# Two-layer gated cross-attention in float32: odd TensorE jobs moved into the shared PSUM bank pairs, a third bank for scores

## What was changed

Odd jobs no longer have a bank of their own: those of place 1, too, use the first bank of the next pair, and so wait for the eviction of the job two before them, and are waited for in the same way. Bank 7 becomes a third bank for the `S` jobs, `sumT` and `back`. A feed-forward tile is one job (one bias matmul and four matmuls of 512 columns, one tanh of 512 columns) in place of two jobs of 256. For queries, ScalarE now copies the bank twice, to the place of the high part (rounded) and to that of the low part (whole), and GpSimd subtracts in place; VectorE has no part in it. A `qT` may stand in either place of a slot, with no other `qT` in that slot or its neighbours.

```diff
--- before.py
+++ after.py
@@ -128,9 +128,11 @@
         at = self.claim_dve(slot, "stats", kind, ph, t)
         self.put(self.pool, at + 1, "rstd", kind, ph, t)
         at = self.claim_dve(at + 1, "norm", kind, ph, t) + 1
-        while any((k, 1) in self.x and self.x[k, 1][0] == "qT" for k in (at - 1, at + 1)) or (at, 1) in self.x:
+        while any(self.x.get((s, k), "-")[0] == "qT" for s in (at - 1, at, at + 1) for k in (0, 1)) or (
+                (at, 0) in self.x and (at, 1) in self.x):
             at += 1
-        self.claim_x(at, ("qT", ph, t), (1,))
+        self.claim_x(at, ("qT", ph, t), (1, 0))
+        self.put(self.pool, at, "q_low", ph, t)
         self.put(self.sp, at + 1, "q_store", ph, t)
         return at + 1
 
@@ -167,9 +169,8 @@
                 self.claim_dve(at, "y_max", ph, t)
                 continue
             at = self.claim_x(max(at + 1, f_end), ("fT", ph, t), (0,))
-            for half in (0, 1):
-                at = self.claim_x(at + (1 if half == 0 else 0), ("f", ph, t, half), (1, 0))
-            f_end = at + (self.x.get((at, 0)) == ("f", ph, t, 1))
+            at = self.claim_x(at + 1, ("f", ph, t), (1, 0))
+            f_end = at + (self.x.get((at, 0)) == ("f", ph, t))
             at = self.claim_dve(at + 1, "x_ffn", ph, t)
             self.put(self.sp, at + 1, "x_ffn_store", b, t)
             nxt = PHASE_OF[1, b]
@@ -181,13 +182,11 @@
         first = min(min(w) for w in (self.dve, self.pool, self.act, self.sp))
         last = max(max(w) for w in (self.dve, self.pool, self.act, self.sp, self.sp_end, self.d)) + 1
         self.slots = range(first, last + 1)
-        self.IN_PAIR = {what for (_, k), what in self.x.items() if k == 0}
-        d, a, v, x = [], [], [], []
+        d, a, v = [], [], []
         for s in self.slots:
             for what in self.pe_steps(s):
-                (d if what[0] in ("S", "sumT", "back") else a if what[0] == "ST" or what in self.IN_PAIR else
-                 v if what[0] == "PV" else x).append(what)
-        self.D, self.A, self.V, self.X = ({w: n for n, w in enumerate(k)} for k in (d, a, v, x))
+                (d if what[0] in ("S", "sumT", "back") else v if what[0] == "PV" else a).append(what)
+        self.D, self.A, self.V = ({w: n for n, w in enumerate(k)} for k in (d, a, v))
 
         def count(jobs, *kinds):
             return {w: n for n, w in enumerate(w for s in self.slots for w in jobs.get(s, []) if w[0] in kinds)}
@@ -199,7 +198,7 @@
         self.X_ADD = count(self.pool, "x_add")
         self.X_FFN = count(self.dve, "x_ffn")
         self.Y_MAX = count(self.dve, "y_max")
-        self.Q = {w: n for n, w in enumerate(w for w in self.X if w[0] == "qT")}
+        self.Q = {w: n for n, w in enumerate(w for w in self.A if w[0] == "qT")}
         self.LOAD = count(self.sp, "x_load")
         self.K = count(self.sp, "k_load")
         tiles = {}
@@ -267,9 +266,9 @@
     c_mask, c_len, c_iota, c_row = cols[:, 0:32], cols[:, 32:40], cols[:, 64:68], cols[:, 68:72]
     c_b1, c_len_f = cols[:, 72:73], cols[:, 80:88]
 
-    d_bank = lambda n: psum[:, n % 2, :]
+    d_bank = lambda n: psum[:, (0, 1, 7)[n % 3], :]
     pair = lambda n: psum[:, 2 + 2 * (n % 2):4 + 2 * (n % 2), :]
-    o_bank, the_x_bank = psum[:, 6, :], psum[:, 7, :]
+    o_bank = psum[:, 6, :]
 
     consts_in, weights_in, bias_in = sem("consts_in"), sem("weights_in"), sem("bias_in")
     pick_in, bias_out, f_row_in = sem("pick_in"), sem("bias_out"), sem("f_row_in")
@@ -277,7 +276,7 @@
     d_full, d_free = sem("d_full"), sem("d_free")
     a_full, a_free = sem("a_full"), sem("a_free")
     o_full, o_free = sem("o_full"), sem("o_free")
-    x_full, x_act, q_low = sem("x_full"), sem("x_act"), sem("q_low")
+    q_low = sem("q_low")
     acc_step, r_step, m_step = sem("acc_step"), sem("r_step"), sem("m_step")
     st_step, rs_step, xn_step = sem("st_step"), sem("rs_step"), sem("xn_step")
     x_added, x_ffn_done, y_max = sem("x_added"), sem("x_ffn_done"), sem("y_max")
@@ -318,11 +317,11 @@
 
     def filled(eng, what):
 
-        eng.wait_ge(*((a_full, plan.A[what] + 1) if what in plan.IN_PAIR else (x_full, plan.X[what] + 1)))
+        eng.wait_ge(a_full, plan.A[what] + 1)
 
     def taken(eng, what):
 
-        eng.wait_ge(*((a_free, plan.A[what] + 1) if what in plan.IN_PAIR else (x_act, plan.X[what] + 1)))
+        eng.wait_ge(a_free, plan.A[what] + 1)
 
     def stacks(ph, g, h):
 
@@ -336,8 +335,8 @@
                 pe.wait_ge(q_in[g], 64 * (ph + 1))
                 if not layer:
                     pe.wait_ge(k_in[b % 2][g], 64 * (b // 2 + 1))
-            if n >= 2:
-                pe.wait_ge(d_free, n - 1)
+            if n >= 3:
+                pe.wait_ge(d_free, n - 2)
             parts = stacks(ph, g, h)
             for i, k in enumerate(parts):
                 last = i == len(parts) - 1
@@ -380,19 +379,10 @@
 
         def x_job(what):
             kind, ph = what[0:2]
-            full = a_full if what in plan.IN_PAIR else x_full
-            if what in plan.IN_PAIR:
-                n = plan.A[what]
-                x_bank = pair(n)[:, 0, :]
-                if n >= 2:
-                    pe.wait_ge(a_free, n - 1)
-            else:
-                n = plan.X[what]
-                x_bank = the_x_bank
-                pe.wait_ge(x_act, n)
-                lows = sum(plan.X[w] < n for w in plan.Q)
-                if lows:
-                    pe.wait_ge(q_low, lows)
+            n = plan.A[what]
+            x_bank = pair(n)[:, 0, :]
+            if n >= 2:
+                pe.wait_ge(a_free, n - 1)
             if kind == "maxT":
                 g = what[2]
                 pe.wait_ge(m_step, 2 * group(ph, g) + 2)
@@ -418,14 +408,12 @@
                 for c in range(C):
                     done = nc.tensor.transpose(x_bank[:, P * c:P * c + P], xn_tile(m)[:, P * c:P * c + P], ident[:, :])
             elif kind == "f":
-                t, k = what[2:]
-                taken(pe, ("fT", ph, t))
-                if what == ("f", 0, 0, 0):
+                taken(pe, ("fT", ph, what[2]))
+                if what == ("f", 0, 0):
                     pe.wait_ge(f_row_in, 16)
-                nc.tensor.matmul(x_bank[:, 0:256], ones2[32:34, :], rows[32:34, 256 * k:256 * k + 256], start=True, stop=False)
+                nc.tensor.matmul(x_bank, ones2[32:34, :], rows[32:34, :], start=True, stop=False)
                 for c in range(C):
-                    done = nc.tensor.matmul(x_bank[:, 0:256], xnT[:, c, :], w_ffn[:, c, 256 * k:256 * k + 256],
-                                            start=False, stop=(c == C - 1))
+                    done = nc.tensor.matmul(x_bank, xnT[:, c, :], w_ffn[:, c, :], start=False, stop=(c == C - 1))
             else:
                 stage, i, k = what[1:]
                 pe.wait_ge(weights_in, 16 * 3)
@@ -436,12 +424,12 @@
                 for c in range(C):
                     done = nc.tensor.matmul(x_bank[:, 0:256], left[:, c, P * i:P * i + P], right[:, c, 256 * k:256 * k + 256],
                                             start=(c == 0), stop=(c == C - 1))
-            done.then_inc(full, 1)
+            done.then_inc(a_full, 1)
 
         def sums_back(ph, g):
             n = plan.D["sumT", ph, g]
             taken(pe, ("sums", ph, g))
-            pe.wait_ge(d_free, n - 1)
+            pe.wait_ge(d_free, n - 2)
             for j in range(T):
                 done = nc.tensor.transpose(d_bank(n)[:, P * j:P * j + P], sums[:, P * j:P * j + P], ident[:, :])
             done.then_inc(d_full, 1)
@@ -496,7 +484,7 @@
 
         def take_x(what):
             kind, ph = what[0:2]
-            x_bank = pair(plan.A[what])[:, 0, :] if what in plan.IN_PAIR else the_x_bank
+            x_bank = pair(plan.A[what])[:, 0, :]
             filled(act, what)
             if kind == "maxT":
                 k = group(ph, what[2])
@@ -512,18 +500,17 @@
                 done = nc.scalar.activation(sums[:, :], x_bank, ACT.Copy)
             elif kind == "qT":
                 act.wait_ge(q_out, 32 * plan.Q[what])
-                done = nc.scalar.activation(cq[:, 0, :].bitcast(F32R), x_bank, ACT.Copy)
+                nc.scalar.activation(cq[:, 0, :].bitcast(F32R), x_bank, ACT.Copy)
+                done = nc.scalar.activation(cq[:, 1, :], x_bank, ACT.Copy)
             elif kind == "fT":
                 done = nc.scalar.activation(xnT[:, :, :].rearrange("p c i -> p (c i)"), x_bank, ACT.Copy)
             elif kind == "f":
-                t, k = what[2:]
-                f = xn_tile(norm_no("f", ph, t))
-                done = nc.scalar.activation(f[:, 256 * k:256 * k + 256], x_bank[:, 0:256], ACT.Tanh)
+                done = nc.scalar.activation(xn_tile(norm_no("f", ph, what[2])), x_bank, ACT.Tanh)
             else:
                 stage, i, k = what[1:]
                 out = w_ffn if stage else mid
                 done = nc.scalar.activation(out[:, i, 256 * k:256 * k + 256], x_bank[:, 0:256], ACT.Copy)
```

(20 more changed lines are left out.)

## The program it belongs to

```python
x = x + tanh(g_xattn[0]) * xattn0(ctx, layernorm(x))     # 16 heads of 32, keys masked by length
x = x + tanh(g_ffn[0])   * tanh(layernorm(x) @ weight @ aux_weight1 @ aux_weight2 + bias)
x = x + tanh(g_xattn[1]) * xattn1(ctx, layernorm(x))     # 8 heads of 64, keys masked by a mask
x = x + tanh(g_ffn[1])   * ffn1(layernorm(x))            # quantised gate/up/down, width 1536
# xattn: softmax(Q K^T / sqrt(dh) + mask) V, for each head
```

## Where the time went without the edit

| | before |
|---|---|
| median of 3 runs | 2473.9 us (2472.71 to 2473.97) |
| profiled execution, its own time | 2469.76 us |
| profiled execution, span | 2468.0 us |
| busy in the span: PE, DVE, ACT, POOL | 2112.3, 1547.9, 1147.2, 851.8 us |
| first stage, last score (L345) starts at | 1448.9 us |
| DVE reductions of scores (L558) | 768 of 686 ns, 508.6 us |
| ACT exponentials (L487) | 384 of 1113 ns, 418.3 us |
| POOL pair sums (L707) | 192 of 2394 ns, 457.5 us |

### Profiler output for the unedited kernel

The page is one execution under the profiler, slowest core; times in us unless marked ns, Lnnn a source line. Parts: engine busy times, 40 slices in busy tenths (PEclk is TensorE's granted clock), DMA queues, the critical chain, the costliest instruction groups (busy, mean ns, idle before and its releaser), DMA issues. The chain is left out here.

```text
span 2468.0 us, 28560 instructions
## 1 busy us (share of the span) xinstructions
PE 2112.3 (86%) x9951; PEld 1392.0 (56%) x9951; DVE 1547.9 (63%) x2364; ACT 1147.2 (46%) x1287; POOL 851.8 (35%) x682
## 2 busy tenths in 40 slices
PE   0799899999998999999999686999998979139999
PEld 0544454454554554545545345788886768028887
DVE  2567357657667576676575438677645579975554
ACT  1255334535445445345454131222257757875554
POOL 1155425535536545456265242111112347000000
PEclk9999999999999999999999797999999989569999
DMA  6762276565654665656631515557457745954442
GB/s 166 191 165 61 87 175 148 146 154 144 162 146 119 167 156 143 159 149 150 158 107 36 140 35 209 196 196 248 154 182 288 270 164 212 346 182 160 152 150 93
DMA packets 236433, 398.78 MB, mean 162 GB/s; under 512 B 20170, under 2 KB 108378, under 8 KB 234748
## 3 DMA queue, kind: packets, MB, share of 16 engines
q1 hardware_dynamic: 236292, 396.97, 55.0%
HBM read 242.92 MB, written 153.21 MB: 161 GB/s over the span
## 5 line engine op out<-in xcount | busy, mean ns | idle before, releaser
L558 DVE TENSOR_REDUCE nmax<-psum 128x1 f32<-128x512 f32 x768 | 508.6, 686 | 288.8 <-PE psum L345 286.0
L707 POOL TENSOR_TENSOR acc<-p 128x1024 f32<-128x1024 f32 x192 | 457.5, 2394 | 418.8 <-ACT p L487 211.5
L487 ACT ACTIVATE p<-psum,key_bias 128x1024 f32<-128x1024 f32 x384 | 418.3, 1113 | 308.5 <-PE psum L361 292.4
L345 PE MATMUL psum<-kT,qs 102*128 102x512 f32 (+1 forms) x1024 | 422.9, 462 | 132.9 <-DVE nmax L558 78.2
L345 PEld LDWEIGHTS psum<-kT,qs 102*128 102x128 f32 (+1 forms) x1024 | 189.3, 196 | 354.4 <-DVE nmax L558 216.4
L361 PE MATMUL psum<-qs,kT 98*128 98x512 f32 (+1 forms) x1024 | 311.1, 406 | 2.8 <-DMA qs<-rows 2.3
L377 PE MATMUL psum<-p,v 128*32 128x512 f32 (+1 forms) x1536 | 282.5, 631 | 0.4 <-ACT p L487 0.4
L1268 PE MATMUL psum<-x_hl,w_hl 128*128 128x512 f32 x1152 | 270.0, 396 | 13.4 <-ACT ev L1340 13.3
L1268 PE MATMUL psum<-x_hl,gate_hl 128*128 128x512 f32 x1152 | 273.7, 396 | 4.6 <-issue 4.6
L1315 PE MATMUL psum<-w_hl,o_hl 128*128 128x512 f32 x1152 | 263.4, 391 | 4.8 <-issue 4.8
L1268 PEld LDWEIGHTS psum<-x_hl,w_hl 128*128 128x128 f32 x1152 | 219.4, 191 | 62.5 <-ACT ev L1340 15.6
(11 more groups left out here) (130 smaller groups left out, 2458.9 us busy)
## 6 DMA issues: line engine op xcount, KB each, us to landing
qs<-q_parts SPq DMA_DIRECT2D x192, 256.0 KB
raw_up<-up SPq DMA_DIRECT2D x90, 512.0 KB, 4.4
q_parts<-cq SPq DMA_DIRECT2D x128, 256.0 KB, 3.0
kT<-k_parts SPq DMA_DIRECT2D x96, 256.0 KB
gate<-ev SPq DMA_DIRECT2D x48, 512.0 KB, 3.6
work<-gate SPq DMA_DIRECT2D x48, 512.0 KB, 5.3
up<-ev SPq DMA_DIRECT2D x48, 512.0 KB, 5.3
x<-in_x SPq DMA_DIRECT2D x64, 256.0 KB, 4.8
```

What stands on the lines that cost most here:

```text
L345: done = nc.tensor.matmul(d_bank(n), qs[0:K, g, k, P * j:P * j + P], kT[0:K, b % 2, 4 * g + k, :], start=(i == 0), stop=last)
L487: nc.scalar.activation(p[:, m % P_RING, 2 * pr:2 * pr + 2, :], pair(n), ACT.Exp, bias=key_bias[:, layer, b, kc:kc + 1]).then_inc(a_free, 1)
L558: nc.vector.tensor_reduce(nmax[:, group(ph, g) % 2, col:col + 1], d_bank(n), AX.X, ALU.max).then_inc(d_free, 1)
L707: nc.gpsimd.tensor_tensor(acc[:, k, hs, :], p[:, m % P_RING, hs, :], p[:, (m + 1) % P_RING, hs, :], ALU.add).then_inc(acc_step, 1)
```

## On the chip

Run time stayed within half a per cent, up by 0.29%.

The changed kernel takes 2482.49 us (2475.95 to 2488.49, 20 runs) beside 2475.15 us of the kernel before (20 runs): a ratio of 1.0029, 95% interval [1.0016, 1.0041]. It is 0.3% slower, where 2.5% faster was forecast.

The account below looks back on a forecast made before the run. TensorE was taken to set the first stage's pace, held up by two score banks, with VectorE busy in layer 0; 50 + 20 + 12 - 16 - 4 = 62 us gained gave 2412 us, 2370 to 2455 eight times in ten.

Parts of the forecast that it names:

- the third bank: First stage: TensorE runs one reduction (0.69 us) further ahead, covering most waits for row maxima; about 50 us gained in layer 0.
- the queries: Low part taken off VectorE: 36.6 us of work and 80.5 us of standing removed; 20 us more of stalls gone.
- the joined feed-forward job: Feed-forward tiles: one of two bias matmuls and four weight loads dropped, about 0.4 us for each of 32 tiles; 12 us gained.
- the shared pairs: After query transposes ScalarE holds a pair for two copies; a turned score comes later, 0.4 us for 40 of 64; 16 us lost.
- the first queries: At the start, the first four queries were to lose some 4 us.
- The tail risk: First stage: held pairs and late pair sums outweigh the third bank, VectorE stays layer 0's limit; about 2500 us; slower 0.11.
- late pair sums: GpSimd's pair sums come late and help stall turned scores and exponentials; part of the 2500 us case, slower 0.11.
- the held pairs: Pairs held by some 190 odd jobs, each costing 0.6 us, stall turned scores and exponentials; part of the 2500 us case.

## Afterwards

### Why the prediction was wrong

**The outcome and its main cause.** The prediction summed 50 us for the third bank, 20 for the queries and 12 for the joined feed-forward job, less 16 for the shared pairs and 4 for the first queries: 62 us gained. The change is three parts, and only the banks gain. Two terms failed in sign: the new way of the queries and the joined job cost time where they were to save it. A kernel with the banks alone (odd jobs in the shared pairs, a third bank for scores, the old way of the queries, two feed-forward halves) took 2414.3 us, 2.4% under the kernel before. The whole change took 2482.5 us, 0.3% over it. So the other two parts take back some 66 us, where 28 us more (20 + 12 - 4) were to be gained. Each alone, put on top of the banks, takes nearly everything: with the joined feed-forward job added the ratio to before is 0.998, with the new way of the queries 0.9999, with both 1.0029. In steady state a cycle of eight groups (four slots each) takes 167.2 us before, 160.7 us with the banks alone, 168.2 and 167.1 us with either part added, and 167.3 us with both.

**The bank: right in its mechanism, too small in its size.** The prediction counted 50 us for the third bank and 16 us against it for shared pairs, 34 us in all. The banks alone measured about 60 us; that their 2414 us lie beside the 2412 forecast for the whole change is chance. With everything else changed, going from two score banks to three was worth 61 us (2543.2 to 2482.5 us). The reasoning that VectorE's 16.36 of 20 us in layer 0 leaves little to win was too careful: the weight loads' wait for maxima fell from 189.8 to 127.1 us with the banks alone, and a cycle by 6.5 us. The price of sharing by itself was not measured. The waits of turned scores for ScalarE's query copies are 5.1 us in all in the changed kernel (7.3 us at their weight loads), where 16 us were forecast; and with two score banks and the new queries, sharing and the joined job together added 9 us.

**The low part of the queries: the first step that failed.** The prediction said that taking it off VectorE frees 36.6 us of work and 80.5 us of standing, worth 20 us, and that GpSimd would do it "mostly in its idle time". In the kernel before, with nothing else changed, the new way of the queries cost 2.4% (2533.2 us); on top of the banks alone it also cost 2.4% of the time before, 59 us. There every job stands in the same slot with and without it, and TensorE's wait for pair sums went from 1.1 to 48.0 us. Idle time of an engine that works through a list in order is not free time: GpSimd stood 197.8 us for ScalarE's second copy (282.4 us in the whole change), with finished weights to be summed behind it. Pair sums came late, and TensorE, also in order, stood for them; in the whole change VectorE's wait for roots rose from 11.9 to 50.0 us. At the start, where 4 us were forecast, the ninth group came 18.9 us later with the new queries than without.

With the subtraction one slot later in GpSimd's list, the same work, the changed kernel took 2469.4 us, 13 us less, and the wait for pair sums fell from 33.8 to 5.9 us. But TensorE's wait for the rows of the queries, which are now stored later, rose from 13.5 to 39.4 us, the steady cycle stayed at 167.3 us, and 9 us of the gain lie in the first eight groups. So moving it in the list trades one wait for another.

Nor is GpSimd the whole of it. With the joined job in place, the subtraction on VectorE, still behind two copies and from SBUF, gave 2493.4 us, 11 us more than on GpSimd; straight from the bank behind one copy it gave 2468.1 us, 23 us less by the ratios. So in that arrangement the second copy and what hangs on it (a later input, both inputs in SBUF) is the part that costs, and GpSimd gives half of it back.

**A second effect of the same part: VectorE is held up by GpSimd.** VectorE's copy of maxima (0.17 us otherwise) that began at 651.16 us ended at 652.08, right behind GpSimd's subtraction at 652.05; the next operation, a subtraction of maxima (0.17 us otherwise), ended at 654.37, right behind GpSimd's pair sum at 654.35. Between 100 and 1350 us the copies of maxima in layer 1 went from a mean of 173 to 738 ns. The busy time of VectorE, 1547.9 us before and 1543.6 us after, so barely fell, although 44.2 us of subtractions left it. The Trainium skill, page "SBUF — State Buffer", section "SBUF: two separate sides", says that VectorE in certain forms (a two-port mode, or two SBUF inputs against a GpSimd operation that reads SBUF) and GpSimd share one pair of ports, which one instruction holds to its end while the other "fully blocks". The two ends, 0.03 and 0.02 us apart, agree; the second operation has two SBUF inputs, but whether the copy is of such a form no run shows. What this effect costs by itself was not measured.

**The joined feed-forward job, the second step that failed: a small saving, a large cost.** Forecast was 12 us gained from a bias matmul and weight loads. The saving is there: one product and bias take 3.70 and 0.50 us, two halves 2 x 1.99 and 2 x 0.38 us, so 0.5 us for a tile. But with the joined job put alone into the kernel before the time was 2503.2 us, 1.3% more, and on top of the banks alone it cost 2.2%. The prediction had counted only the work of the job, not what a long job does to the engines that wait for it. In one group of the kernel with the banks and the joined job TensorE stood 2.23 us for maxima while VectorE was busy 4.93 of 5 us, then ran the product while VectorE had 0.07 of 5 us and waited 6.37 us. That group took 31.2 us, with halves 21.5 us; over a cycle the difference is 7.5 us. In the kernel before it is not longer waiting that matches the loss: between 400 and 1300 us the matmuls wait 62.5 us with the joined job and 61.2 without, while the granted clock goes from 0.98 to 0.94. Joining also moved other jobs one to three slots earlier, VectorE's norms among them, and no run tells this from the length of the job itself.

**The clock, not in the prediction at all.** Many waits of 2 to 4 us were followed by a lower granted clock: 0.67 of full behind the 2.23 us wait (it comes once in a cycle, and each time so), 0.58 around a wait of 3.44 us for a pair sum, that is, part of the time at 1.2 GHz and part at 2.4. The product then took 5.16 and not 3.70 us, the sums 3.64 and not 1.92 us; in these two places the slower job alone adds 1.5 and 1.7 us to the wait. Not every such wait has this behind it: in the kernel before, four waits of 2.21 us (one ends at 752.22 us) were followed by 5 us at 1.00, and with the banks and the new queries one of 3.29 us was too. In the kernel before with the joined job alone the mean clock from 100 to 1300 us went from 0.97 to 0.93. The Trainium skill, page "TensorE: Matmul & The Clock Gate", section "What's actually happening", says that the slow level is the default and that activity releases it; that the clock in these two places fell behind the waits and was back at 1.00 in the windows behind them agrees.

**The tail risk.** The prediction gave 0.11 to a slower kernel, and named pairs held by odd jobs and late pair sums as the way there. The late pair sums came (exponentials, too, waited 39.7 us for them and not 13.4), the held pairs did not, and the joined job it had not named at all. That the total came out so near the kernel before is a gain of 60 us and a loss of 66 us that happen to be near each other.

**What stays open.** The costs of the two parts do not add: about 54 and 59 us each on the banks alone, but 66 us together. Up to the ninth group they do (8.9, 18.9 and 29.2 us); in the steady part they do not (41.0, 41.0 and 34.9 us). There the matmuls' waits between 400 and 1300 us, 59.0 us with the banks alone, are 87.4, 94.7 and 90.9 us: with both parts other waits stand in place of those that each has alone, and not their sum. Why they fall so, no run shows. How the 59 us of the queries divide into the second copy, the standing wait and the held ports no run shows; only with the joined job in place, where the whole part costs 12 us, was it taken apart (23 us for the second copy with what hangs on it, 11 us back from GpSimd). And the length of the joined job was not told from the moves that come with it.

### What to carry to other kernels

Where every engine follows a fixed list of jobs, read "idle" as a place in that list: a job moved to an engine with time to spare still holds back all that stands behind it until its input comes, so put it behind work that is ready, look at what then waits for its output, or leave it out. Joining two jobs into one saves their fixed costs, but a long job on the limiting engine can starve the engines it feeds, and joining moves what stands behind it, so price it by a run, or at least by the waits and the clock around it. And measure the parts of a bundled change one by one: here one part gave 2.4%, and the two others took it all back.

### What the runs showed of the hardware that was not expected

- VectorE's operations of about 0.17 us on 8 or 16 columns took up to 2.28 us; in the two followed one by one a GpSimd operation was running, and they ended 0.02 and 0.03 us behind it. VectorE's subtraction with both inputs in SBUF took 822 ns in the mean (median 692, longest 1314), from the PSUM bank 690 ns (median 692, longest 693): it is not slower as such, some of them are stretched.
- Waits of TensorE of 2.23 us, in a stream that was busy before them, were followed by a granted clock of 0.50 to 0.68 of full in the next 5 us, five times of five (banks and joined job); waits of 2.21 us in the kernel before were followed by 1.00 four times and by 0.50 once.
